# x read a second time in blocks and turned 32 by 32 on VectorE instead of on TensorE, in a graph attention layer with layer norm

### What is the reference?

```
z_l = x @ W_lang.T ; z_g = x @ W_grav.T ; v = x @ W_V.T
zn  = z_l / max(norm(z_l), EPS)
A_l = max(zn @ zn.T, 0) * not_eye
A_g = exp(-max(sq + sq.T - 2 z_g @ z_g.T, 0) / (2 sigma^2)) * not_eye
K_l, K_g = each * adj, divided by its row sum (at least EPS)
out = (w_l * K_l + (1 - w_l) * K_g) @ v
y   = layernorm(x + out @ W_O.T)
```

### What was edited?

TensorE's four turns of x a group are taken out. Instead x is loaded twice: once by nodes, for the residual, and once in a block layout `x_blocks`, in four transfers of 32 partitions with rows of 512 bytes. VectorE transposes the 32 by 32 blocks of it into `xt_whole`, an x^T whose features are in a permuted order; the weights' columns are permuted in the same way at setup. ScalarE takes the high part of x^T from there, and GpSimd, not VectorE, the low part. This work now runs two groups ahead, in the last part of a group's iteration. P and Q are turned into PSUM banks of their own. The nodes' copy of x has two buffers instead of four, and the loops handle two groups in a round instead of four.

```diff
+    def blocks_of(g, parity, x_group):                                   # SyncE
+        if g is not None:
+            sp.wait_ge(xt_turned, GB * (g - 1))
+        for q in range(P // Q):
+            sp.dma_start(x_blocks[parity][q * Q:(q + 1) * Q],
+                         x_group[:, :, q * P:(q + 1) * P].rearrange("b (j p) d -> p (b j) d", p=Q))\
+                .then_inc(blocks_loaded[parity][q], 16)
...
-    def transfers(g, slot, y_before=None, x_after=None):
+    def transfers(g, parity, y_before=None, x_before=None, x_ahead=None):
+        if x_before is not None:
+            for b in range(GB):
+                sp.wait_ge(y_stored[b], 16 * (g - DEPTH))
+                sp.dma_start(x_nodes[1 - parity][:, b], x_before[b]).then_inc(x_loaded[1 - parity][b], 16)
         if g is not LAST:
             scale_to_rows(g)
+        if x_ahead is not None:
+            blocks_of(g + AHEAD, parity, x_ahead)
         if y_before is not None:
-            store(g - DEPTH, slot, y_before)
-        if x_after is not None:
-            for b in range(GB):
-                sp.wait_ge(y_stored[b], 16 * (g - DEPTH + 1))
-                sp.dma_start(x_nodes[slot][:, b], x_after[b]).then_inc(x_loaded[slot][b], 16)
+            store(g - DEPTH, parity, y_before)
         if g is not LAST:
             coef_to_rows(g)

# TensorE, iteration
         for b in range(GB):
-            if not last:
-                pe.wait_ge(xt_lo_made, GB * (g + 1) + b)
-                turn_x(g + 1, (slot + 1) % XB, b)
...
             value(g, parity, b)
             if b == 0:
                 turn_p(g, before == 0)
             if b == 1:
-                turn_q(g)
+                turn_q(g, before == 0)

# ScalarE
     def split_x(g, parity, b):
-        act.wait_ge(xt_made, GB * g + b + 1)
-        hi_of(xt_hi[parity][:, :, b], xt_ps[:]).then_inc(xt_hi_made, 1)
+        act.wait_ge(xt_turned, GB * g + b + 1)
+        hi_of(xt_hi[parity][:, :, b], xt_whole[b][:]).then_inc(xt_hi_made, 1)
...
+        split_t(g + 1, 3)
+        if ahead:
+            act.wait_ge(v_made, GB * (g + 1))
+        for b in range(GB):
+            if ahead:
+                split_x(g + AHEAD, parity, b)
+            split_t(g + 1, RING + b)

# VectorE
-    def split_x(g, parity, b):
-        dve.wait_ge(xt_hi_made, GB * g + b + 1)
-        lo_of(xt_lo[parity][:, :, b], xt_ps[:], xt_hi[parity][:, :, b]).then_inc(xt_lo_made, 1)
+    def turn_x(g, parity, b, first=False):
+        if b == 0:
+            for q in range(P // Q):
+                dve.wait_ge(blocks_loaded[parity][q], loads(g, parity))
+        if not first:
+            dve.wait_ge(xt_lo_made, GB * (g - 1) + b + 1)
+        nc.vector.transpose(xt_whole[b][:].rearrange("p c (j r) -> p c j r", r=Q),
+                            x_blocks[parity][:, b * C:(b + 1) * C].rearrange("p j (c r) -> p c j r", r=Q))\
+            .then_inc(xt_turned, 1)
...
         edges_g(g)
         edges_lt(g, before)
+        edges_gt(g)
+        split_t(g + 1, 0)
+        split_t(g + 1, 1)
         if before:
             split_k(g - 1)
-        edges_gt(g)
-        for t in range(NT):
-            split_t(g + 1, t)
-            if t == 4:
+        split_t(g + 1, 2)
+        for b in range(GB):
+            if ahead:
+                turn_x(g + AHEAD, parity, b)
+            if b == 0:
+                split_t(g + 1, 3)
+            split_t(g + 1, RING + b)
+            if b == 1:
                 coefficients(g)

# GpSimd
+    def split_x(g, parity, b):
+        pool.wait_ge(xt_hi_made, GB * g + b + 1)
+        nc.gpsimd.tensor_tensor(xt_lo[parity][:, :, b], xt_whole[b][:], xt_hi[parity][:, :, b].bitcast(F32),
+                                ALU.subtract).then_inc(xt_lo_made, 1)
...
             edges_l(g)
+            if ahead:
+                for b in range(GB):
+                    split_x(g + AHEAD, parity, b)
```

More of the change, by code:

```diff
@@ L45 @@
 RING = 4
-XB = 4
 DEPTH = 2
-PEELED = 6
-ROUNDS = (NG - PEELED - DEPTH) // XB
+AHEAD = 2
+HEAD = 4
+TAIL = 4
+ROUNDS = (NG - HEAD - TAIL) // 2
+Q = 32
 EPS = 1e-8
@@ L66 @@
 GRAM_ORDER = [e for e, a in PROJECT_ORDER[:C]]
-assert NT == 2 * RING and GB == RING and PEELED + ROUNDS * XB + DEPTH == NG and PEELED % XB == DEPTH
+assert NT == 2 * RING and GB == RING and HEAD + 2 * ROUNDS + TAIL == NG and HEAD % 2 == 0
 def attention_layernorm(nc, x, adj, w_lang, w_grav, w_v, w_o, gate_logit, log_sigma, y):
@@ L130, in attention_layernorm @@
         wl_raw, wg_raw, wv_raw, wo_raw = (sb(f"{n}_raw", [P, C, D]) for n in ("wl", "wg", "wv", "wo"))
-        x_nodes = [sb(f"x_nodes{i}", [P, GB, D])[:] for i in range(XB - 2)] + [wo_raw[:], wv_raw[:]]
+        x_nodes = [wo_raw[:], wv_raw[:]]
+        x_blocks = [sb(f"x_blocks{i}", [P, GB * C, P]) for i in range(2)]
+        xt_whole = [sb(f"xt_whole{b}", [P, C, N]) for b in range(GB)]
         in_wl = wl_raw[:].rearrange("p c d -> p (c d)")
@@ L181, in attention_layernorm @@
         wvo_made, wvo_hi_made, wvo_lo_made = sem("wvo_made"), sem("wvo_hi_made"), sem("wvo_lo_made")
-        x_loaded = [[sem(f"x_loaded{i}_{b}") for b in range(GB)] for i in range(XB)]
+        x_loaded = [[sem(f"x_loaded{i}_{b}") for b in range(GB)] for i in range(2)]
+        blocks_loaded = [[sem(f"blocks_loaded{i}_{q}") for q in range(P // Q)] for i in range(2)]
         y_stored = [sem(f"y_stored{b}") for b in range(GB)]
-        xt_made, t_made, v_made, o_made = sem("xt_made"), sem("t_made"), sem("v_made"), sem("o_made")
-        gram_made, turned = sem("gram_made"), sem("turned")
+        xt_turned, t_made, v_made, o_made = sem("xt_turned"), sem("t_made"), sem("v_made"), sem("o_made")
+        gram_made, turned_p, turned_q = sem("gram_made"), sem("turned_p"), sem("turned_q")
         xt_hi_made, xt_lo_made = sem("xt_hi_made"), sem("xt_lo_made")
@@ L210, in by_rows, with loads, by_chunks @@
             return w.rearrange("(c p) d -> p c d", p=P)
-        def x_loads(g, slot):
-            return 16 + (g - slot) * (16 // XB)
+        def loads(g, parity):
+            return 16 + (g - parity) * 8
+        def by_chunks(w):
+            return w.rearrange("p (i c r) -> p c i r", c=C, r=Q)
         NS = NEWTON * 4
@@ L225, in _ @@
             sp.dma_start(wg_raw[:], by_rows(w_grav)).then_inc(wg_loaded, 16)
+            blocks_of(None, 0, x[0:GB])
+            sp.dma_start(wo_raw[:], by_rows(w_o)).then_inc(wo_loaded, 16)
+            sp.dma_start(wv_raw[:], by_rows(w_v)).then_inc(wv_loaded, 16)
+            sp.dma_start(adj_sb, adj).then_inc(adj_loaded, 16)
+            sp.dma_start(scalars[:, 0:1], gate_logit.partition_broadcast(P)).then_inc(gate_loaded, 16)
+            sp.dma_start(scalars[:, 1:2], log_sigma.partition_broadcast(P)).then_inc(sigma_loaded, 16)
+            blocks_of(None, 1, x[GB:2 * GB])
+            sp.wait_ge(wot_made, C)
             for b in range(GB):
                 sp.dma_start(x_nodes[0][:, b], x[b]).then_inc(x_loaded[0][b], 16)
[L228 to L237, removed]
-                for b in range(GB):
-                    sp.dma_start(x_nodes[slot][:, b], x[slot * GB + b]).then_inc(x_loaded[slot][b], 16)
-            x_slots = x.rearrange("(i q b) n d -> i q b n d", q=XB, b=GB)
-            y_slots = y.rearrange("(i q b) n d -> i q b n d", q=XB, b=GB)
+            x_pairs = x.rearrange("(i q b) n d -> i q b n d", q=2, b=GB)
+            x_odd = x[(HEAD - 1) * GB:(NG - 1) * GB].rearrange("(i q b) n d -> i q b n d", q=2, b=GB)
+            y_pairs = y.rearrange("(i q b) n d -> i q b n d", q=2, b=GB)
             def store(g, slot, to):
@@ L277, in transfers @@
                 if g is not LAST:
                     coef_to_rows(g)
[L280 to L287, removed]
@@ L288, in _, with group @@
-            transfers(LAST - 1, 0, y_before=y_slots[NG // XB - 1, 0])
-            transfers(LAST, 1, y_before=y_slots[NG // XB - 1, 1])
-            store(LAST - 1, 2, y_slots[NG // XB - 1, 2])
+            def group(of, g):
+                return of[g * GB:(g + 1) * GB]
+            for g in range(HEAD):
+                transfers(g, g % 2, y_before=group(y, g - DEPTH) if g >= DEPTH else None,
+                          x_before=group(x, g - 1) if g > DEPTH else None, x_ahead=group(x, g + AHEAD))
+                if g == 0:
+                    sp.wait_ge(w_lo_made, 3 * C)
+                    for b in range(GB):
+                        sp.dma_start(x_nodes[1][:, b], x[GB + b]).then_inc(x_loaded[1][b], 16)
@@ new lines, in _ @@
+            with sp.Fori(0, ROUNDS) as i:
+                transfers(2 * i + HEAD, 0, y_before=y_pairs[i + 1, 0], x_before=x_odd[i, 0],
+                          x_ahead=x_pairs[i + 3, 0])
+                transfers(2 * i + HEAD + 1, 1, y_before=y_pairs[i + 1, 1], x_before=x_pairs[i + 2, 0],
+                          x_ahead=x_pairs[i + 3, 1])
+            for g in range(NG - TAIL, NG):
+                transfers(g, g % 2, y_before=group(y, g - DEPTH), x_before=group(x, g - 1),
```

(216 more changed lines are left out.)

25 lines of the change are left out of this document (10 added, 15 removed).

### Where does the old version spend its time?

The page is one execution under the profiler, slowest core; times in us unless marked ns, Lnnn a source line. Parts: engine busy times, 40 slices in busy tenths (PEclk is TensorE's granted clock), DMA queues, the critical chain, the costliest instruction groups (busy, mean ns, idle before and its releaser), DMA issues.

```text
span 1201.8 us, 19478 instructions
## 1 busy us (share of the span) xinstructions
PE 1180.0 (98%) x6329; PEld 1016.3 (85%) x6329; DVE 897.6 (75%) x1785; ACT 461.2 (38%) x802; POOL 319.7 (27%) x888
## 2 busy tenths in 40 slices
PE   9999999999999999999999999999999999999993
PEld 8888888888888888888888888888888888888882
DVE  5557787778787777777777778777878777777777
ACT  4323433344433344433243443334443333443322
POOL 0012322123333123332222332222333312333222
PEclk9999999999999999999999999999999999999996
DMA  7100212323312323321322321232221233221112
GB/s 247 36 10 27 91 33 88 97 80 97 97 50 66 96 83 92 96 63 51 96 96 79 96 83 37 90 96 79 96 96 49 65 96 95 80 96 59 56 62 105
DMA packets 97028, 96.42 MB, mean 80 GB/s; under 512 B 54113, under 2 KB 54241, under 8 KB 96993
## 3 DMA queue, kind: packets, MB, share of 16 engines
q1 hardware_dynamic: 96992, 95.96, 26.0%
HBM read 62.19 MB, written 33.74 MB: 80 GB/s over the span
## 4 chain that ended last, share of the span: by engine, by line
PE 95%; DVE 2%; issue 1%; DMA 1%; POOL 1%; ACT 0%; SPq 0%; DVEq 0%; POOLq 0%
PE ring L306 44%; PE ring L334 10%; PE ring L332 10%; PE ring L333 10%; PE gram_ps L345 5%; PE gram_ps L347 5%; PE gram_ps L346 5%; PE xt_ps L313 5%; PE turn_ps L366 2%; DMA wg_raw<-in_L_gnn_W_grav 1%; DVE stats L853 0%; PE gram_ps L306 0%; DVE t_lo L655 0%; PE turn_ps L306 0%; DVE wo_raw L848 0%
## 5 line engine op out<-in xcount | busy, mean ns | idle before, releaser
L306 PE MATMUL ring<-xt_hi,u_hi 128*128 128x512 f32 x640 | 249.0, 389 | 0.0
L306 PE MATMUL ring<-xt_lo,u_hi 128*128 128x512 f32 x640 | 249.0, 389 | 0.0
L306 PE MATMUL ring<-xt_hi,u_lo 128*128 128x512 f32 x640 | 249.0, 389 | 0.0
L655 DVE TENSOR_TENSOR t_lo<-ring,t_hi 128x512 fp32r<-128x512 f32 x256 | 170.7, 688 | 98.9 <-ACT t_hi L515 98.8
L515 ACT ACTIVATE t_hi<-ring 128x512 fp32r<-128x512 f32 x256 | 149.5, 595 | 207.8 <-PE ring L306 204.9
L332 PE MATMUL ring<-wvo_hi,xt_hi 128*128 128x512 f32 x512 | 210.6, 411 | 0.0
L334 PE MATMUL ring<-wvo_hi,xt_lo 128*128 128x512 f32 x512 | 200.6, 392 | 0.0
L333 PE MATMUL ring<-wvo_lo,xt_hi 128*128 128x512 f32 x512 | 199.9, 390 | 0.0
L1005 POOL TENSOR_TENSOR root<-root 128x4 f32<-128x4 f32 x96 | 19.1, 199 | 615.0 <-DVE root L760 610.0
L515 ACT ACTIVATE v_hi<-ring 128x512 fp32r<-128x512 f32 x128 | 76.6, 598 | 208.8 <-PE ring L334 208.8
L345 PE MATMUL gram_ps<-t_hi,xt_hi 128*128 128x256 f32 x512 | 144.9, 283 | 1.5 <-DVE t_lo L655 1.5
(11 more groups left out here) (145 smaller groups left out, 1906.9 us busy)
## 6 DMA issues: line engine op xcount, KB each, us to landing
x_nodes<-in_x SPq DMA_DIRECT2D x64, 256.0 KB, 3.6
out_y<-x_nodes SPq DMA_DIRECT2D x64, 256.0 KB, 4.8
wl_raw<-coef_dram SPq DMA_DIRECT2D x31, 512.0 KB, 4.1
wo_raw<-in_x SPq DMA_DIRECT2D x32, 256.0 KB, 3.5
wv_raw<-in_x SPq DMA_DIRECT2D x32, 256.0 KB, 3.5
out_y<-wo_raw SPq DMA_DIRECT2D x32, 256.0 KB, 4.9
out_y<-wv_raw SPq DMA_DIRECT2D x32, 256.0 KB, 3.5
wg_raw<-scale_dram SPq DMA_DIRECT2D x31, 256.0 KB, 4.8
```

What stands on the lines that cost most here:

```text
L306: last = nc.tensor.matmul(out, lhsT, rhs, start=(n == 0), stop=(n == len(pairs) - 1))
L655: return nc.vector.tensor_tensor(out, whole, hi.bitcast(F32), ALU.subtract)
```

### How long did it take before?

| | |
|---|---|
| time, median of 3 runs | 1203.77 us (1203.38 to 1203.87) |
| profiled execution: time, span | 1204.01 us, 1201.8 us |
| busy, PE | 1180.0 us, 98% |
| busy, DVE | 897.6 us, 75% |
| busy, ACT | 461.2 us, 38% |
| busy, POOL | 319.7 us, 27% |
| chain that ended last | PE 95%, of it the turns of x (xt_ps) 5% |
| DMA | 96.42 MB, 97028 packets, mean 80 GB/s |

### What did the forecast say?

TensorE was taken to bound the kernel before; 1204 us plus 87 for the alternation and 45 for late blocks made 1336, rounded to 1330 us, range 1275 to 1385; setup (4 us) and the last two groups (3.5 us back) nearly cancelled.

### Did it help?

The edit cost 29.6% of the run time.

The changed kernel takes 1560.31 us (median of 4 runs, 1558.25 to 1561.93) against 1203.82 us before: the ratio is 1.2961, 95% interval 1.2938 to 1.2983. It is slower, as forecast, but by 356.5 us where 126 were forecast, and above the top of the range (1385 us).

What follows compares the result with a forecast made beforehand.

Steps and rivals of the forecast that it cites:

- the alternation: Group's end: VectorE's turns of x and subtractions alternate in step with ScalarE; 2.9 us longer a group, 87 us over thirty.
- the wait for the blocks: Block loads, issued behind the scale's round trip, land after about 26 us: 1 to 2 us more a group, some 45 us.
- four turns at 0.44 us a group: Turns of x taken from TensorE: 1.76 us a group, 55 us over 31 groups if nothing else moved.
- From the fifth subtraction to the next Gram products: Group's end, subtractions, turns, ScalarE pairs, coefficients and last aggregation added up: 10.6 us, where it took 5.97 before.
- A longer setup: Before the groups: setup, GpSimd's low parts included, takes 4 us more.
- The other side: Rival: alternation overlaps more, blocks land early, TensorE stays the bound; about 1150 us; faster was given 0.13.

### Why was the forecast right in its sign and wrong in its size?

The main cause, shown: the changed kernel puts work that is wanted only in the next group in front of work that TensorE waits for in this one. VectorE turns x for two groups ahead, and ScalarE takes its high parts, between the last subtractions of the present projections; both engines run in program order, so everything the turns wait for delays TensorE. The longest of these waits is for the blocks of x, for which VectorE stands still 232.3 us in all. With these turns and high parts moved behind the subtractions, and nothing else, the kernel took 1153.9 us instead of 1560.3 us.

One group of the changed kernel, Gram products to Gram products, in microseconds:

| | us a group | from |
|---|---|---|
| before | 35.68 | trace |
| four turns of x less on TensorE | -1.78 | 33.90 with the turns last |
| turns and high parts of x between the subtractions (the alternation), with the clock it costs | +7.06 | 40.96 with the block loads issued first, less 33.90 |
| VectorE's wait for late blocks, with the clock it costs | +6.24 | 47.20 less 40.96 |
| after | 47.20 | trace |

The group shown is one of the shorter ones. The first Gram products of the first and of the 31st group of the changed kernel (timeline):

```profile
48.16 0.37 PE L365 MATMUL gram_ps<-t_hi,xt_hi 128*128 128x256 f32 x1
...
1475.65 0.41 PE L365 MATMUL gram_ps<-t_hi,xt_hi 128*128 128x256 f32 x1
```

These 30 groups, the ones that load ahead, take 1427.5 us, 47.58 us each; before they took 1069.8 us (1119.10 less 49.35), 35.66 us each. So the whole loss, 356.5 us, lies in them. The two terms of the forecast, 87 us for the alternation and 45 us for the wait for the blocks, measured 161 us (1364.9 less 1203.8, with the block loads issued first) and, on top of that, 195 us (1560.3 less 1364.9).

- That TensorE bounds the kernel before, and that four turns at 0.44 us a group are what it stands to gain, was right: 1.76 us forecast, 1.78 measured.
- That VectorE and ScalarE would go in step at the end of a group, a turn, two ScalarE pieces and a subtraction a round, was right in kind and too small in size. The forecast had 2.9 us more a group; with the block loads issued first, so that the alternation was left without the wait, a group took 5.28 us more than before (40.96 less 35.68). From the fifth subtraction to the next Gram products the forecast had 10.6 us, the changed kernel has 11.86, and 0.77 of the difference is the last aggregation at the lower clock (1.45 us for 0.68). With the block loads first the Gram products, partly at the lower clock, took 6.92 us instead of 5.75, so that the fifth subtraction began 29.10 us into the group where 27.95 was forecast. VectorE's transpose took 704 ns; 690 were assumed. The Trainium skill's page "Vector Engine (DVE) Microarchitecture Reference", section 3.8, has the transpose pass one element per cycle and lane; the trace agrees in so far as a transpose took 704 ns beside 685 for a subtraction of that shape.
- That a wait for the blocks would add only 1 to 2 us a group was the step that failed. The forecast rightly saw that the blocks are issued in the group that turns them, and had VectorE wanting them about 26 us in (it was 26.2), but it worked out no time to landing: with the issue put at 21 us, 1 to 2 us of wait mean blocks that are there 6 to 7 us later. Issued 23.4 us into the group, they were there 10.0 us later, and VectorE waited 7.2 us for them. With the block loads issued first the kernel took 1364.9 us, so this term is worth 195 us and not 45. With rows of 2 KB over all partitions at the same place in the order, which leaves the turned x with other entries than it should have, it took 1464.4 us: about half of the term was the form of the loads.
- The lower clock was left out of the sum. In the two long waits near the end of a group (3.1 and 3.7 us long) TensorE's granted clock falls, and the stretch behind the last wait is at 0.52, so mostly at the 1.2 GHz level; matmuls of 512 columns come 0.427 us apart instead of 0.227, and the Gram products take 7.68 us instead of 5.75. With matmuls that nobody reads in the waits the clock stayed at 0.988 and the kernel took 1514.3 us, 46 us less, a term that the forecast put at nothing. The Trainium skill's page "TensorE: Matmul & The Clock Gate", section "What's actually happening", knows just these two levels, and section "Wait — 56ns, not 53.3ns?" gives 426.7 and 215.7 ns for 512 columns; the first agrees with the trace, the second is 11 ns below what is measured here.
- A longer setup, put at 4 us, was not there: the first projections start at 23.6 us of the span, where they started at 24.8.
- The other side, about 1150 us with the alternation hidden, was the right price for the wrong kernel: with the turns behind the subtractions the change took 1153.9 us.

### What carries over to other kernels?

Work that runs ahead belongs behind the work of the present stage in the order of every engine that it shares; "two groups ahead" gives no slack when its place in the order is between two things that the bound engine waits for. Before taking a load for prefetched, compare its issue with its first use in the same trace: here it was 2.8 us for a landing of 10. And moving loads forward can cost as well: the same move that saved 195 us in one order cost 70 us in the other, since it pushed a short round trip that others wait for behind two megabytes.

### What did the runs show of the hardware that was not expected?

- Four loads of 256 KB with rows of 512 bytes onto 32 partitions each landed in 7.9 us (median), the same bytes with rows of 2 KB over 128 partitions in 6.2 us, at the same place in the queue. The Trainium skill's page "DMA: Bandwidth & Descriptors", section "Specifications", names 512 bytes as enough for the full rate; here such rows were slower, though the number of partitions differs too.
- The scale's store, 2 KB in single elements, takes 8.3 us from its issue to the next step in the kernel before (596.47 to 604.80), and 11.5 us with the block loads first and the turns last, where 2 MB of loads are issued just before it.
- GpSimd's 128 subtractions, 1.30 us each with the turns last, cost VectorE nothing that shows: its 256 subtractions of projections took 688 ns each there, and 688 ns in the kernel before.
